# Moving a second normalisation and a row split from the sequence loop to the expert stage

**Profiler page.** One profiled execution on the slowest core, in us unless ns is written; L12 is line 12 of the kernel. 1 busy time (PEld: TensorE's weight loads), 2 busy tenths in 40 slices (PEclk: granted clock), 3 DMA queues, 4 the chain that ended last, 5 costly groups with the idle time before them and its releaser, 6 DMA issues.

```text
span 418.1 us, 10668 instructions
## 1 busy us (share of the span) xinstructions
PE 338.6 (81%) x3161; PEld 256.1 (61%) x3186; DVE 310.7 (74%) x730; ACT 197.4 (47%) x391; POOL 189.5 (45%) x190
## 2 busy tenths in 40 slices
PE   0686856868768743879999999999999999999970
PEld 0565745646556532357777777777777776767750
DVE  2899999999999669949666666666666666756650
ACT  2789788788897712245333333333323332424320
POOL 1566556575656400332555444545544345433221
PEclk9999578677586655599999999999999999999995
DMA  7735556555564410021233322323322223331312
GB/s 253 256 114 180 176 166 237 164 175 186 181 213 147 142 38 6 13 66 27 43 49 53 44 45 41 53 47 51 51 45 49 38 40 52 53 49 28 41 15 23
DMA packets 30428, 38.16 MB, mean 91 GB/s; under 512 B 5216, under 2 KB 26848, under 8 KB 30272
## 3 DMA queue, kind: packets, MB, share of 16 engines
q1 hardware_dynamic: 22912, 27.41, 20.3%
q0 software_dynamic: 7488, 10.39, 15.9%
HBM read 28.28 MB, written 9.50 MB: 90 GB/s over the span
## 4 chain that ended last, share of the span: by engine, by line
PE 51%; DVE 27%; issue 7%; ACT 6%; DMA 4%; DVEq 1%; SPq 1%; POOL 1%; POOLq 1%; ACTq 0%
PE bank L1067 24%; PE bank L1092 23%; DVE weights L682 5%; DVE x2n L693 3%; DVE kq L663 3%; PE bank L1052 2%; DMA seq_in<-normed_rows,gather_row 2%; ACT weights L538 2%; DVE raw L836 2%; DVE x2split L699 1%; ACT masked L545 1%; DVE rotary L653 1%; DVE rotary L650 1%; DVE rotary L641 1%; DVE rotary L640 1%
## 5 line engine op out<-in xcount | busy, mean ns | idle before, releaser
L599 ACT ACTIVATE raw<-bank,b1c 128x256 f32<-128x256 f32 (+1 forms) x192 | 72.9, 430 | 148.2 <-PE bank L1067 146.7
L1067 PE MATMUL bank<-rotary,weights 128*128 128x256 bf16 (+1 forms) x1152 | 114.3, 253 | 3.5 <-DVE rotary L871 2.4
L518 POOL DMA_INDIRECT out_rows<-context,scatter_row x39 | 63.5, 1628 | 112.9 <-DVE context L912 103.5
L1067 PEld LDWEIGHTS bank<-rotary,weights 128*128 x1152 | 98.5, 98 | 19.5 <-issue 5.1
L490 POOL DMA_INDIRECT seq_in<-normed_rows,gather_row x39 | 44.5, 1142 | 41.0 <-DVE scatter_row L858 24.0
L902 DVE TENSOR_TENSOR context<-bank,raw 128x256 f32<-128x256 f32 x39 | 15.1, 420 | 50.2 <-PE bank L1092 49.6
L1092 PE MATMUL bank<-weights,kq 128*128 x308 | 51.4, 324 | 1.0 <-issue 0.4
L471 POOL TENSOR_SCALAR_AFFINE_SELECT masked<-masked 128x512 f32<-128x512 f32 x48 | 40.2, 866 | 26.3 <-ACT masked L545 26.2
L1092 PE MATMUL bank<-weights,masked 128*128 x293 | 49.0, 324 | 0.8
L944 PE MATMUL bank<-cstb,kq 128*128 128x128 bf16 x256 | 27.1, 273 | 26.9 <-DVE kq L663 14.6
L1092 PEld LDWEIGHTS bank<-weights,kq 128*128 128x128 bf16 x320 | 30.6, 98 | 19.5
(11 more groups left out here) (116 smaller groups left out, 459.0 us busy)
## 6 DMA issues: line engine op xcount, KB each, us to landing
weights<-w_in SPq DMA_DIRECT2D x16, 1024.0 KB, 5.7
seq_in<-x_in SPq DMA_DIRECT2D x16, 128.0 KB, 2.1
context<-ctx_in SPq DMA_DIRECT2D x16, 128.0 KB, 2.2
out_rows<-seq_in SPq DMA_DIRECT2D x16, 128.0 KB, 1.7
normed_rows<-x2split SPq DMA_DIRECT2D x16, 128.0 KB, 1.8
raw<-b_in_ SPq DMA_DIRECT2D x1, 1024.0 KB, 9.2
cst<-const_in_ SPq DMA_DIRECT2D x1, 736.5 KB, 4.4
seq_in<-normed_rows,gather_row POOLq DMA_INDIRECT x39, 3.0
```

The costliest lines, as they stand in the source:

```text
L518: pool.indirect_dma_start(out=out, out_offset=bass.IndirectOffsetOnAxis(ap=scatter_row[:, unit:unit + 1], axis=0), in_=yout[side], in_offs ...
L599: last = nc.scalar.activation(act32[:, c * ROWS:c * ROWS + n], h_ps[pair][:, c % 2 * ROWS:c % 2 * ROWS + n], ACT.Gelu, bias=b1c[:, bass.ds ...
L1067: last = nc.tensor.matmul(h_ps[c // 2][:, c % 2 * ROWS:c % 2 * ROWS + rows], weights[:, bass.ds(e * (8 * CHUNK) + d * 2 * CHUNK + c // 2 * ...
```

**Starting point.**

| | before |
|---|---|
| median of 3 runs | 419.35 us (419.24 to 420.47) |
| profiled execution, its own time | 420.51 us |
| its span in the profile | 418.1 us |
| TensorE (PE) busy | 338.6 us, 81% |
| VectorE (DVE) busy | 310.7 us, 74% |
| ScalarE (ACT) busy | 197.4 us, 47% |
| GpSimd (POOL) busy | 189.5 us, 45% |

**Computes.**

```python
x = x + jnp.tanh(g_xattn[0]) * retention(_layernorm(x), ctx, ctx)

def ffn(x, router_w, w1, b1, w2, b2):
    logits = jnp.einsum('bsd,de->bse', x, router_w)
    probs = softmax(logits)
    weights, idx = top_k(probs, 2)
    weights = weights / sum(weights)
    dispatch = sum(one_hot(idx, 8) * weights[..., None], axis=-2)
    h = gelu(einsum('bsd,edh->besh', x, w1) + b1)
    out_e = einsum('besh,ehd->besd', h, w2) + b2
    return einsum('besd,bse->bsd', out_e, dispatch)

x = x + jnp.tanh(g_ffn[0]) * ffn(_layernorm(x), router_w, w1, b1, w2, b2)
```

**Change tried.** In the loop, x2 is no longer made. x1 itself is transposed for the router, whose weights are centred once (the mean of each column is taken off), so that the row's mean drops out of the logits. x1 is stored to DRAM twice: to the output and to a second array of rows. The mean and variance of each row are kept in `beside`; their inverse roots are taken for all sixteen sequences together after the loop, multiply the gap between the two best logits, and are stored with the dispatch weights beside the rows. In the expert stage the gathered float32 x1 rows are normalised on VectorE, two tiles ahead and behind the weighing; TensorE transposes them in float32; ScalarE writes the high part and VectorE the low part. The logits are copied as VectorE's first operation of a step, and ScalarE's copy of the transposed rows and the router's product move to other places in the step. `D` is 256, `E` 8, `P` 128, `DC` 2.

```diff
+ROW = D + E + 2
@@ SyncE, loop step
-                    sp.wait_ge(x2lo_ok, num(i, n - 1))
-                    sp.dma_start(normed_dram[bass.ds(num(i, n - 2) * P, P), 0:D],
-                                 x2split[(n - 2) % SLOTS][:, :].bitcast(F32)).then_inc(x2_out[n % 2], 16)
...
+                    sp.dma_start(out[rows, :], xin[(n - 1) % SLOTS]).then_inc(x1_out[(n - 1) % 2], 16)
+                    sp.dma_start(rows_dram[rows, 0:D], xin[(n - 1) % SLOTS]).then_inc(rows_out[(n - 1) % 2], 16)
@@ GpSimd, loop step: one inverse root a step, not two; then the copy of the second moments
                 if real(i, n + 2):
 
                     pool.wait_ge(khi_ok, num(i, n + 3))
                     pool.tensor_tensor(ksplit[:, :, 1::2, :], twice(krot), ksplit[:, :, 0::2, :],
                                        ALU.subtract).then_inc(k_ok, 1)
+                    inverse_root(i, n + 2)
+                if real(i, n - 1):
+                    own(pool, mean2_ok, num(i, n))
+                    pool.tensor_copy(beside[:, bass.ds(num(i, n - 1), 1), E:E + 2],
+                                     moments2[:, :].unsqueeze(1)).then_inc(kept, 1)
             over_sequences(step)(pool)
+            pool.wait_ge(kept, B)
+            pool.tensor_scalar(veps2[:, :], rstd2, EPS, None, ALU.add).then_inc(veps2_ok, 1)
+            pool.wait_ge(veps2_ok, 1)
+            pool.tensor_tensor(rstd2, veps2[:, :], minus_half[:, :], ALU.pow).then_inc(rstd2_ok, 1)
@@ GpSimd, expert stage
-                    pool.wait_ge(gate_ok, tile[0] + 2)
+                    pool.wait_ge(rowsT_made, tile[0] + 2)
                     gather(shift(tile, 3))
@@ ScalarE, loop step
-                if real(i, n - 2):
-                    act.wait_ge(x2T_made, num(i, n - 1))
-                    nc.scalar.copy(x2T[:, :, :], r_ps[:, 0:D]).then_inc(x2T_ok, 1)
...
                     split_high(split_here(i, n)[0])
+                if real(i, n - 1):
+                    act.wait_ge(x2T_made, num(i, n))
+                    nc.scalar.copy(x2T[:, :, :], r_ps[:, 0:D]).then_inc(x2T_ok, 1)
...
-                    act.wait_ge(x2n_ok, num(i, n))
-                    nc.scalar.copy(x2split[(n - 1) % SLOTS][:, 0:D], x2n[:, :]).then_inc(x2hi_ok, 1)
@@ ScalarE, expert stage
+            def rows_high(tile):
+                t, k, par, one = tile
+                n = P if one else ROWS
+                act.wait_ge(rowsT_made, t + 1)
+                nc.scalar.copy(rowsT[par][:, 0, :, 0:n], t_ps[:, :, 0:n]).then_inc(rowsThi_ok, 1)
+            rows_high((0, 0, 0, False))
...
                     last.then_inc(gelu_ok, 1)
+                if tile_exists(shift(tile, 1)):
+                    rows_high(shift(tile, 1))
@@ VectorE, ahead of the loop
+            dve.wait_ge(rw_mean_made, 1)
+            nc.vector.tensor_tensor(rw_centred[:, :, :], rw[:, :, :],
+                                    logit_ps.unsqueeze(1).to_broadcast([P, DC, E]),
+                                    ALU.subtract).then_inc(rw_centred_ok, 1)
@@ VectorE, loop step
             def step(i, n):
+                if real(i, n - 2):
+                    keep_logits(i, n - 2)
                 if real(i, n - 1):
                     first_residual(i, n - 1)
                     stats_second(i, n - 1)
...
-                if real(i, n - 2):
-                    keep_logits(i, n - 2)
                 if real(i, n + 2):
                     rotary_q_terms(i, n + 2)
                     rotary_q(i, n + 2)
-                if real(i, n - 1):
-                    normalise_second(i, n - 1)
                 if real(i, n):
                     for q in split_here(i, n):
                         split_low(q)
-                if real(i, n - 1):
-                    low_second(i, n - 1)
@@ VectorE, routing
-            nc.vector.tensor_tensor(gap[:, :], best[:, 1, :], best[:, 0, :], ALU.subtract).then_inc(gap_ok, 1)
+            then(nc.vector.tensor_tensor(gap[:, :], best[:, 1, :], best[:, 0, :], ALU.subtract))
+            dve.wait_ge(rstd2_ok, 1)
+            nc.vector.tensor_tensor(gap[:, :], gap[:, :], rstd2, ALU.mult).then_inc(gap_ok, 1)
@@ VectorE, expert stage
-            def rows_transposed(tile):
-                dve.wait_ge(rowsT_made, t + 1)
...
-                nc.vector.tensor_copy(rowsT[par].rearrange("p s c n -> p (s c) n")[:, :, 0:n],
-                                      t_ps[:, 0:4 * ROWS].rearrange("p (s n) -> p s n", s=4)[:, :, 0:n]
-                                      ).then_inc(rowsT_ok, 1)
+            def normalise_rows(tile):
...
+                dve.wait_ge(gathered[par], 16 * units_of_parity_through(tile))
+                nc.vector.tensor_copy(slot_gate[:, bass.ds(units[0][0], len(units))].unsqueeze(2),
+                                      rows_in[par][:, 0:len(units), bass.ds(e + D, 1)]).then_inc(gate_ok, 1)
+                for half in range(len(units)):
+                    nc.vector.tensor_scalar(rows_in[par][:, half, 0:D], rows_in[par][:, half, 0:D],
+                                            rows_in[par][:, half, D + E:D + E + 1],
+                                            rows_in[par][:, half, D + E + 1:D + E + 2],
+                                            ALU.subtract, ALU.mult).then_inc(rowsn_ok, 1)
+            def rows_low(tile):
...
+                dve.wait_ge(rowsThi_ok, t + 1)
+                nc.vector.tensor_tensor(rowsT[par][:, 1, :, 0:n], t_ps[:, :, 0:n], rowsT[par][:, 0, :, 0:n],
+                                        ALU.subtract).then_inc(rowsT_ok, 1)
...
             def step_c(tile):
                 for pair in range(4):
                     split(tile, pair)
-                    if pair == 2 and tile_exists(shift(tile, 1)):
-                        rows_transposed(shift(tile, 1))
+                if tile_exists(shift(tile, 1)):
+                    rows_low(shift(tile, 1))
...
                 if tile_exists(shift(tile, -1)):
                     weigh(shift(tile, -1))
+                if tile_exists(shift(tile, 2)):
+                    normalise_rows(shift(tile, 2))
@@ TensorE, ahead of the loop
+            for d in range(DC):
+                last = nc.tensor.matmul(logit_ps, outT[:, 0:P], rw[:, d, :], start=(d == 0), stop=(d == DC - 1))
+            last.then_inc(rw_mean_made, 1)
+            pe.wait_ge(rw_centred_ok, 1)
@@ TensorE, loop step (transpose_x1 takes xin, not x2n; router takes rw_centred)
-                if real(i, n - 2):
-                    transpose_normed(i, n - 2)
                 if real(i, n + 1):
                     transpose_kq(i, n + 1)
-                if real(i, n - 2):
-                    router(i, n - 2)
+                if real(i, n - 1):
+                    transpose_x1(i, n - 1)
                 if real(i, n):
                     values(i, n)
+                if real(i, n - 1):
+                    router(i, n - 1)
@@ TensorE, expert stage
-                pe.wait_ge(gathered[par], 16 * units_of_parity_through(tile))
+                pe.wait_ge(rowsn_ok, units_through(tile))
...
-                for n in range(4):
+                for d in range(DC):
                     for half in range(len(parts(tile))):
-                        last = nc.tensor.transpose(t_ps[:, at:at + P], rows_in[par][:, half, n * P:(n + 1) * P],
-                                                   identity_b)
+                        last = nc.tensor.transpose(t_ps[:, d, half * P:(half + 1) * P],
+                                                   rows_in[par][:, half, d * P:(d + 1) * P], identity)
```

More of the change, by code:

```diff
@@ L128, in build @@
         w2_rows = w2.rearrange("e h d -> (e h) d")
-        normed_dram = nc.dram_tensor("normed_rows", [TOKENS, D + E], F32, kind="Internal").ap()
+        rows_dram = nc.dram_tensor("x1_rows", [TOKENS, ROW], F32, kind="Internal").ap()
         cst = sb("cst", [P, NCONST], F32)
@@ L134, in build @@
         gate = sb("gate", [P, 2], F32)
-        minus_half = sb("minus_half", [P, 2], F32)
+        minus_half = sb("minus_half", [P, B], F32)
         rw = sb("rw", [P, DC, E], F32)
+        rw_centred = sb("rw_centred", [P, DC, E], F32)
         b1c = sb("b1c", [P, E * HC], F32)
@@ L145, in build @@
         act32 = raw[:, E * D:E * D + HC * ROWS]
-        seq_in = sb("seq_in", [P, SLOTS * (D + E)], F32)
+        seq_in = sb("seq_in", [P, SLOTS * ROW], F32)
         context = sb("context", [P, SLOTS, D + HD], F32)
@@ L152, in build @@
         stats = sb("stats", [P, 6], F32)
[L154 to L157, removed]
+        mean1 = sb("mean1", [P, 2], F32)
+        veps = sb("veps", [P, 1], F32)
+        veps2 = sb("veps2", [P, B], F32)
+        rstd = sb("rstd", [P, SLOTS], F32)
+        beside = sb("beside", [P, B, E + 2], F32)
+        moments2 = sb("moments2", [P, 2], F32)
+        mean2, rstd2 = beside[:, :, E], beside[:, :, E + 1]
         rotary = sb("rotary", [P, 5 * D], F32)
@@ L167, in build @@
         stats2 = sb("stats2", [P, 6], F32)
-        x2n = sb("x2n", [P, D], F32)
```

(94 more changed lines are left out.)

19 lines of the change are left out of this document (2 added, 17 removed).

**Forecast.** The prediction took VectorE to set the loop's pace and TensorE the expert stage's. From 419.4 us it took 16 us for the loop and added 2 us net elsewhere: about 405 us, range 397.5 to 412.5 us.

**Effect.** New time over old: 0.9958, so close to no change.

| | before | after |
|---|---|---|
| median | 420.1 us (419.0 to 420.89, 20 runs) | 418.11 us (416.17 to 420.28, 20 runs) |
| ratio to before | 1 | 0.9958, 95% interval 0.9944 to 0.9972 |
| profiled execution, its own time | 420.51 us | 420.28 us |
| its span in the profile | 418.1 us | 418.5 us |

The change makes the kernel faster by 0.4%, some 2 us, where 14 us were forecast.

The account below looks back on a forecast made before the run.

Parts of the forecast that it names:

- the expert stage's start: Expert stage, once at its start: normalise, high copy and low subtraction stand in line, about +2 us.
- The price of the removed pair: Sequence loop, VectorE: dropping the normalisation (1.17 us) and its low part (0.61 us) saves 1.78 us per sequence, leaving about 6.7 us.
- GpSimd's new order of work: Loop, follow-up theory: GpSimd's new order holds the 7.9 us step; putting it back gives about 7.4 us, 6 to 8 us overall.
- the load of the rows of x: Loop, follow-up theory: x and context loads behind a fresh weight load hold the step; earlier weight loads save 4 to 8 us.
- The hand-overs: Loop: VectorE, ScalarE and TensorE lie close together with hand-overs between, so the step is about 7.4 us, 1.1 us less.
- The set-up of the centred weights: Set-up of the centred router weights: adds about 1 us.
- The last normalisation leaving the way to the routing: Between loop and routing: the last sequence's normalisation, 1.17 us and its hand-overs, drops out, about -2 us.
- The steady expert stage: Expert stage, wide tiles: TensorE would not feel the added work; the old copy ended over 3 us before the next hidden product.
- the narrow ones: Expert stage, narrow tiles: the added work may cost 1 us.

**Why the prediction was right in direction and wrong in size.**

The forecast was 405 us; the measured time was 418.1 us, against 420.1 us before. The main cause: of the 1.78 us a step put down to the removed VectorE operations, only 0.88 us was their own price. The rest was VectorE waiting for GpSimd, and 0.67 us of it moved to the operations that stayed, so the loop won 6.8 us where 16 us were forecast. A second cause showed in the profiled execution: the expert stage's start cost 4 us more than forecast, 3.3 us of it because TensorE's clock fell twice there.

**The price of the removed pair, the step that failed.** The forecast took the loop's second normalisation at 1.17 us and its low part at 0.61 us, 1.78 us a step, from their mean durations in the trace, and put VectorE at 6.7 us a step without them. (It read a step near 8.5 us from nine low parts in 80 us, which would give 8.9 us; the trace has 8.49 us, so that term was right.) Measured: from 60 to 100 us VectorE is busy 36.89 of 40.00 us at a step of 7.94 us (57.99 to 89.75 us for four), so 7.3 us. The 0.6 us between lies in operations that nobody touched. In the kernel before, the normalisation began while GpSimd made the low part of k, and ended 0.15 us after that was done:

```profile
63.56 1.25 DVE L693 TENSOR_SCALAR x2n<-seq_in,moments,rstd 128x256 f32<-128x256 f32 x1
...
63.33 1.33 POOL L483 TENSOR_TENSOR kq<-rotary,kq 128x512 bf16<-128x512 f32 x1
```

After the change GpSimd still makes it, and another operation of VectorE's pays: the q sum in one step, a low weight part in another.

```profile
62.10 1.35 DVE L676 TENSOR_TENSOR rotary<-rotary 128x256 f32<-128x256 f32 x1
...
69.50 0.43 DVE L676 TENSOR_TENSOR rotary<-rotary 128x256 f32<-128x256 f32 x1
...
102.38 2.20 DVE L700 TENSOR_TENSOR weights<-weights  x1
```

```profile
62.02 1.16 POOL L475 TENSOR_TENSOR kq<-rotary,kq 128x512 bf16<-128x512 f32 x1 [2.35 <-ACT kq L564]
...
102.34 1.16 POOL L475 TENSOR_TENSOR kq<-rotary,kq 128x512 bf16<-128x512 f32 x1 [3.44 <-ACT kq L564]
```

The same q sum takes 0.43 us alone and 1.35 us beside GpSimd; a low weight part 1.21 us alone and 2.20 us beside it. The proof is a run of the kernel before with GpSimd's low part of k cut from 512 to 32 columns: the normalisation fell from 1.17 to 0.41 us with no edit to it, and the kernel by 16 us, more than the whole change was to bring. The pair's own price there is 0.88 us (0.41 and 0.47 us). The same cut in the changed kernel brought the q sum from 0.84 to 0.43 us and the kernel down by some 8 us. The sign was in the trace before: the expert stage has a scaling of the same 128x256 shape at 0.60 us for two.

The Trainium skill, page "SBUF — State Buffer", section "Who interferes with whom", has this rule: VectorE and GpSimd share one pair of ports, a VectorE instruction with two SBUF inputs contends with a GpSimd instruction that reads SBUF, scalings may contend too, and whoever comes first holds the pair for its whole instruction. The trace agrees: the q sum took 1.35 us and not 0.43 us where it began 0.08 us behind GpSimd's operation, and it ended 0.27 us after that one.

**What else could have held the loop.** Two rivals fell. One is GpSimd's new order of work: putting its root and copy ahead of the low part of k, as before, gave 422.2 us, 0.7% above the kernel before. The other is the load of the rows of x: that order together with weight loads issued ahead of the stores, so that the rows land in 2.1 us and not 4.4, gave 419.4 us, level with the kernel before. VectorE was then busy 39.16 of 40 us, in operations grown to 1.68 us (low weight parts) and 1.12 us (low part of q).

**The hand-overs came out at the size forecast.** The forecast allowed 0.7 us a step between VectorE's own time and the step; 7.94 less 7.3 us is 0.6 us. Some of that is luck: in the run just told this idle time was nearly gone and the step stayed the same. So the steady step fell by 0.55 us and not 1.1 us, and from the first to the last residual the kernel won 6.8 us where 16 us were forecast.

**The small terms of the loop's ends were right.** The set-up of the centred weights was to cost 1 us: VectorE waits 0.97 us for the column means and takes 0.17 us to subtract them, and the first residual came 1.5 us later. The last normalisation leaving the way to the routing was to win 2 us: 2.2 us.

**The steady expert stage was right, its start was not.** Wide tiles did not slow down (146.29 and 146.17 us), and the narrow ones cost 1.6 us for the 1 us forecast. The start was to cost 2 us for the longer chain of normalise, high part and low part. It cost 6.1 us in the profiled execution: 3.3 us because TensorE's clock fell from 2.4 to 1.2 GHz twice behind its waits for that chain, so that two hidden products took 7.1 us and not 5.43 us, and the 2.8 us left are put down to the chain itself. The forecast had no term for the clock. With idle products in the gaps the clock stayed up, both took 5.43 us, and over four executions the kernel came out some 1.5 us below the changed one, a difference at the edge of the noise. The fall is not certain: in the trace of the changed kernel with the low part of k cut, which has this start and no idle products, both products took 5.43 us as well.

**What stays open.** With the low part of k cut in both kernels, the one with the change is 1.8% slower, and the loop's step is the same, 7.2 us, though VectorE idles for 9% of it. So in a loop without that wait for GpSimd the change did not pay, and even the pair's own 0.88 us was not won; which of the waits seen there (for the rows' load, for ScalarE's high weight parts) holds that step was not tried. ScalarE was then busy 36.83 of 40 us. What decides in which executions the clock falls is open too.

**What to carry to other kernels.**

Price a removed operation by what it takes when nothing stands beside it (its shortest occurrence, or the same shape elsewhere in the trace), not by its mean: here the mean was 1.17 us, the shortest 0.41 us. If the long occurrences begin and end with another engine's operation, removing the operation hands the wait on, and the operation to move is the other engine's. Even that price is won only if no other engine or load is close behind: here it was not won in the loop once the wait was gone. When work is added in front of TensorE at a stage's start, allow for a fall of its clock beside the wait itself: 3.3 us of 6.1 us in the execution profiled here, nothing in another trace.

**What the runs showed of the hardware that was not expected.**

GpSimd loses as well where VectorE is first. In the changed kernel adding epsilon to one column took GpSimd 0.39 us at best and 1.19 us behind a low weight part of VectorE's; the power on one column took 0.57 us at best and 1.40 us behind one that began at 95.27 us:

```profile
87.56 1.59 DVE L700 TENSOR_TENSOR weights<-weights  x1 [0.51 <-ACT weights L540]
...
88.04 1.19 POOL L457 TENSOR_SCALAR veps<-mean 128x1 f32<-128x1 f32 x1
...
95.03 0.39 POOL L457 TENSOR_SCALAR veps<-mean 128x1 f32<-128x1 f32 x1
...
95.51 1.40 POOL L459 TENSOR_TENSOR rstd<-veps,minus_half 128x1 f32<-128x1 f32 x1
```

Transposing the gathered rows in float32 cost TensorE nothing more: four float32 transpositions of 128x128 took 0.60 us a wide tile at a clock of 1.00, eight of bfloat16 0.61 us before.
